# Graph attention with layer norm: first weights by chunk of four heads, weights turned by transposes, new orders on all engines, four graphs normalised on ScalarE

**Profile.** One profiled execution on the slowest core, in us unless ns is written; L12 is line 12 of the kernel. 1 busy time (PEld: TensorE's weight loads), 2 busy tenths in 40 slices (PEclk: granted clock), 3 DMA queues, 4 the chain that ended last, 5 costly groups with the idle time before them and its releaser, 6 DMA issues.

```text
span 98.9 us, 2741 instructions; the slowest of 8 cores (96.5 to 98.9 us)
## 1 busy us (share of the span) xinstructions
PE 87.5 (88%) x952; PEld 76.6 (77%) x952; DVE 64.4 (65%) x282; ACT 65.8 (67%) x242; POOL 59.5 (60%) x77
## 2 busy tenths in 40 slices
PE   5999399999999299999999999999999997999600
PEld 5988387888998188888788898999998895989400
DVE  0070373784996105984799165995899989959840
ACT  5330645499599999689556999879999994310000
POOL 2000000599155793999984999399188887844870
PEclk9999999999999999999999999999999999999975
DMA  1979979899800000000000000000000022021224
GB/s 49 285 219 259 237 229 333 298 99 231 329 40 3 0 7 0 0 0 0 7 0 7 0 0 0 13 0 3 0 7 0 0 86 80 0 106 60 80 83 159
DMA packets 3726, 8.18 MB, mean 83 GB/s; under 512 B 384, under 2 KB 1664, under 8 KB 3712
## 3 DMA queue, kind: packets, MB, share of 16 engines
q1 hardware_dynamic: 3712, 8.00, 28.1%
HBM read 6.42 MB, written 1.57 MB: 81 GB/s over the span
## 4 chain that ended last, share of the span: by engine, by line
PE 66%; DMA 9%; ACT 8%; POOL 4%; DVE 4%; issue 3%; SPq 1%; POOLq 1%; DVEq 0%
PE ps_proj L323 12%; PE ps_proj L325 10%; PE ps_proj L324 10%; PE ps_probsT L408 10%; DMA neg_scores<-w_first 9%; PE ps_scores L396 7%; PE ps_proj L432 5%; PE ps_o L415 5%; ACT probs L577 4%; PE ps_proj L340 3%; POOL rstd L265 2%; ACT xT_hi L605 2%; PE ps_o L340 2%; ACT probsT L586 1%; PE ps_probsT L340 1%
## 5 line engine op out<-in xcount | busy, mean ns | idle before, releaser
L577 ACT ACTIVATE probs<-neg_scores,neg_max 128x128 f32<-128x128 f32 x96 | 37.2, 391 | 1.3 <-DVE neg_max L722 1.3
L722 DVE CUSTOM_DVE_ANT_0 neg_scores<-ps_scores,adj_sb 128x128 f32<-128x128 f32 x96 | 21.0, 286 | 4.8 <-PE ps_scores L396 4.8
L577 ACT ACTIVATION_READ_ACCUMULATOR probs<-neg_scores,neg_max 128x1 f32 x96 | 18.3, 190 | 0.0
L586 ACT ACTIVATE probsT<-ps_probsT 128x512 f32<-128x512 f32 x24 | 14.0, 584 | 5.0 <-PE ps_probsT L408 5.0
L323 PE MATMUL ps_proj<-w_hi,xT_hi 128*128 128x384 f32 x48 | 17.4, 362 | 0.0
L240 POOL TENSOR_TENSOR folded<-neg_scores 128x512 f32<-128x512 f32 x12 | 15.4, 1285 | 2.7 <-DVE neg_max L722 2.7
L408 PE MATMUL ps_probsT<-ident,probs 128*128 128x128 f32 x96 | 14.7, 276 | 2.2 <-ACT probsT L586 2.2
L325 PE MATMUL ps_proj<-w_lo,xT_hi 128*128 128x384 f32 x48 | 16.2, 337 | 0.0
L324 PE MATMUL ps_proj<-w_hi,xT_lo 128*128 128x384 f32 x48 | 16.1, 336 | 0.0
L408 PEld LDWEIGHTS ps_probsT<-ident,probs 128*128 128x128 f32 x96 | 11.3, 140 | 4.8 <-ACT probs L577 2.6
L283 POOL TENSOR_TENSOR w_lo<-probsT,w_hi 128x1152 fp32r<-128x1152 f32 x1 | 2.7, 2677 | 16.9 <-ACT w_hi L614 16.9
(11 more groups left out here) (77 smaller groups left out, 161.5 us busy)
## 6 DMA issues: line engine op xcount, KB each, us to landing
xb<-x_rows SPq DMA_DIRECT2D x2, 768.0 KB, 18.2
out<-z SPq DMA_DIRECT2D x8, 192.0 KB, 1.9
neg_scores<-x_turned SPq DMA_DIRECT2D x3, 256.0 KB, 4.0
neg_scores<-w_first SPq DMA_DIRECT2D x3, 256.0 KB, 8.6
x_raw<-x_turned SPq DMA_DIRECT2D x1, 768.0 KB, 13.9
probsT<-w_v SPq DMA_DIRECT2D x1, 576.0 KB, 10.6
z<-w_o SPq DMA_DIRECT2D x1, 576.0 KB, 15.1
adj_sb<-adj SPq DMA_DIRECT2D x2, 256.0 KB, 12.3
```

The costliest lines, as they stand in the source:

```text
L577: ex = act.activation(probs[:, s % PROBS, j, :], neg_scores[n][:, h, :], ACT.Exp, bias=neg_max[n][:, h:h + 1], scale=-1.0, accum_out=prob_ ...
L586: act.activation(probsT[:, s % PROBS_T, :, :].rearrange("p j n -> p (j n)"), ps_probsT[:, :], ACT.Copy).then_inc(pT_done, 1)
L722: op = dve.tensor_tensor_reduce(neg_scores[n][:, h, :], ps_scores[j][:, i * N:(i + 1) * N], adj_sb[:, G, :], -2.0, NEG_INIT, ALU.add, ALU.min,
```

**Timings so far.**

- time, median of 3 runs: 100.78 us (100.32 to 100.78)
- profiled execution, its own time: 100.73 us
- its span on the slowest core (core 3): 98.9 us; other cores 96.5 to 98.6 us
- PE busy: 87.5 us, 88% of the span
- PE weight load busy: 76.6 us, 77%
- ScalarE (ACT) busy: 65.8 us, 67%
- VectorE (DVE) busy: 64.4 us, 65%
- GpSimd (POOL) busy: 59.5 us, 60%
- HBM read, written: 6.42 MB, 1.57 MB

**Computes.**

```python
# x [64,128,384], adj [64,128,128]; 12 heads of 32
q = (x @ Wq.T).reshape(b, n, 12, 32)
k = (x @ Wk.T).reshape(b, n, 12, 32)
v = (x @ Wv.T + bv).reshape(b, n, 12, 32)
bias = (adj + adj)[:, None]
scores = einsum('bqhd,bkhd->bhqk', q, k) * 384 ** -0.5 + bias
row_nonzero = any(scores != 0, axis=-1, keepdims=True)
scores = where(row_nonzero, scores, -inf)
p = nan_to_num(softmax(scores, axis=-1))
out = einsum('bhqk,bkhd->bqhd', p, v).reshape(b, n, 384) @ Wo.T + bo
y = x + out
result = (y - mean(y)) / sqrt(var(y) + 1e-5)
```

**Change tried.** The first two chunks of Wq and Wk columns come as six loads of 128 KB, ordered by the chunk of four heads and then by the chunk of the contraction, in place of three loads of 256 KB; adj's first half is loaded ahead of the third chunk's weights. The projections of chunk 0 are complete before those of chunk 1, with the first scores between them, and the second group of warm-up matmuls is gone. VectorE writes the head weights out to 32 columns a head, and TensorE turns them by one transpose a cell, where four matmuls against the identity did it before. GpSimd takes over the low part of the third chunk's weights. ScalarE normalises graphs 3 to 6, VectorE graph 7, GpSimd graphs 0 to 2. The lists of all engines are in a new order.

```diff
-FIRST_WARM, SECOND_WARM = 10, 4
+WARM = 10
...
-        def first_columns(w, c):
-            return w[:, 0:2, c, 0:2 * P]
+        def chunk_columns(w, t, c):
+            return w[:, 0:2, c, t * P:(t + 1) * P]
 
         def third_columns(w):
             return w[:, 0:2, :, 2 * P:C]
+
...
+
+        def normalised(G):
+
+            if G < ACT_FIRST:
+                return normed, G + 1
+            return (act_normed, G - ACT_FIRST + 1) if G < GRAPHS - 1 else (last_normed, 1)
...
-            def load_first(c):
-                sp.dma_start(w_first_raw[:, c], w_first[c]).then_inc(w_first_loaded[c], DMA)
+            def load_w(t, c):
+                sp.dma_start(w_qk_raw[:, t, c], w_qk[t, c]).then_inc(w_loaded[t][c], DMA)
...
             for c in range(CK):
                 load_x0(c)
-                load_first(c)
+                load_w(0, c)
+            for c in range(CK):
+                load_w(1, c)
+            load_adj(0)
             sp.dma_start(w_third_raw, w_third).then_inc(w_third_loaded, DMA)
-            load_adj(0)
             sp.dma_start(wv_raw, w_v).then_inc(wv_loaded, DMA)
...
+            def w_third_low():
+                pool.wait_ge(w_third_hi, 1)
+                pool.tensor_tensor(third_columns(w_lo).rearrange("p n c m -> p (n c) m"),
+                                   w_third_raw.rearrange("p n c m -> p (n c) m"),
+                                   third_columns(w_hi).bitcast(FP32).rearrange("p n c m -> p (n c) m"),
+                                   ALU.subtract).then_inc(w_third_split, 1)
...
                 pool.wait_ge(eps_done, G + 1)
+                if G >= ACT_FIRST + 2:
+                    pool.wait_ge(act_normed, G - ACT_FIRST - 1)
                 pool.tensor_tensor(rstd[n][:, :], var_eps[n][:, :], minus_half[:, :], ALU.pow).then_inc(rstd_done, 1)
-                if G >= GRAPHS - 2:
+                if G == GRAPHS - 1:
                     return
                 pool.wait_ge(rstd_done, G + 1)
-                pool.tensor_scalar(shift[:, :], mean_var[n][:, 0:1], -1.0, rstd[n][:, 0:1], ALU.mult, ALU.mult)\
+                pool.tensor_scalar(shift[n][:, :], mean_var[n][:, 0:1], -1.0, rstd[n][:, 0:1], ALU.mult, ALU.mult)\
                     .then_inc(shift_done, 1)
+                if G >= ACT_FIRST:
+                    return
                 pool.wait_ge(shift_done, G + 1)
-                pool.tensor_scalar(z_sb[:, G % Z, :], z_sb[:, G % Z, :], rstd[n][:, 0:1], shift[:, 0:1],
+                pool.tensor_scalar(z_sb[:, G % Z, :], z_sb[:, G % Z, :], rstd[n][:, 0:1], shift[n][:, 0:1],
                                    ALU.mult, ALU.add).then_inc(normed, 1)
...
-            def project_first():
-
...
+            def project_first(t, c):
+
+                def part(kind, w, x, start, stop):
+                    return pe.matmul(bank_of((kind, 0, t))[:, :], w[:, 0 if kind == "q" else 1, c, t * P:(t + 1) * P],
+                                     x[:, 0, c, :], start=start, stop=stop)
+
+                pe.wait_ge(x_high, c + 1)
+                pe.wait_ge(w_high, w_count(t, c))
+                part("q", w_hi, xT_hi, c == 0, False)
+                part("k", w_hi, xT_hi, c == 0, False)
+                pe.wait_ge(x_split, c + 1)
+                part("q", w_hi, xT_lo, False, False)
+                part("k", w_hi, xT_lo, False, False)
+                pe.wait_ge(w_split, w_count(t, c))
+                q = part("q", w_lo, xT_hi, False, c == CK - 1)
+                k = part("k", w_lo, xT_hi, False, c == CK - 1)
+                if c == CK - 1:
+                    q.then_inc(q_ready, 1)
+                    k.then_inc(k_ready, 1)
...
                 for s in range(BURST * b, BURST * (b + 1)):
                     probs_times_v(ps_o, s)
 
             def turn_cell_weights(bank, i):
 
-                for j in range(RG):
-                    head = weight[:, i * RG + j:i * RG + j + 1].to_broadcast([P, D])
-                    mm = pe.matmul(bank[j * D:(j + 1) * D, i * N:(i + 1) * N], head, ident[:, :], start=True, stop=True,
-                                   tile_position=(0, j * D))
-                return mm
+                return pe.transpose(bank[:, i * N:(i + 1) * N], weight_rows[:, i * P:(i + 1) * P], ident[:, :])
...
             pe.wait_ge(zeros_set, 1)
-            warm_up(FIRST_WARM)
-            project_first()
+            warm_up(WARM)
+            project_first(0, 0)
+            project_first(0, 1)
+            project_first(0, 2)
+            project_first(1, 0)
             scores(0)
+            project_first(1, 1)
+            project_first(1, 2)
+            turn_probs(0)
             project_q(0, 2)
+            scores(1)
             project_k(0, 2)
-            turn_probs(0)
-            scores(1)
             project_v(0)
             turn_probs(1)
             project_v(1)
+            scores(2)
             turn_probs(2)
             project_v(2)
             turn_probs(3)
+            project_k(1, 0)
+            turn_probs(4)
+            project_q(1, 0)
+            turn_probs(5)
             project_v(3)
-            turn_probs(4)
-            turn_probs(5)
+            turn_probs(6)
+            project_q(1, 1)
+            turn_probs(7)
+            scores(3)
+            burst_times_v(0)
             turn_weights(0)
-            burst_times_v(0)
-            scores(2)
-            project_q(1, 0)
-            turn_probs(6)
-            project_k(1, 0)
-            turn_probs(7)
-            project_q(1, 1)
             turn_probs(8)
-            scores(3)
+            project_q(1, 2)
             project_k(1, 1)
             turn_probs(9)
+            project_k(1, 2)
+            turn_probs(10)
             turn_weights(1)
+            scores(4)
             burst_times_v(1)
-            project_q(1, 2)
-            turn_probs(10)
-            project_k(1, 2)
             turn_probs(11)
+            turn_weights(2)
             project_v(4)
             turn_probs(12)
-            scores(4)
+            burst_times_v(2)
+            scores(5)
             turn_probs(13)
-            turn_weights(2)
-            burst_times_v(2)
             project_v(5)
             turn_probs(14)
+            project_out(0)
+            turn_probs(15)
             project_v(6)
-            turn_probs(15)
+            turn_probs(16)
             project_v(7)
-            turn_probs(16)
-            scores(5)
             turn_probs(17)
-            project_out(0)
-            turn_probs(18)
             turn_weights(3)
             burst_times_v(3)
+            turn_probs(18)
+            project_out(1)
             turn_probs(19)
-            project_out(1)
+            project_out(2)
             turn_probs(20)
-            project_out(2)
-            turn_probs(21)
             turn_weights(4)
             burst_times_v(4)
+            turn_probs(21)
+            project_out(3)
             turn_probs(22)
-            project_out(3)
+            project_out(4)
+            turn_probs(23)
             turn_last_weights(0)
+            turn_last_weights(1)
             last_times_v(0)
-            turn_probs(23)
-            project_out(4)
-            turn_last_weights(1)
             last_times_v(1)
             project_out(5)
             project_out(6)
...
+            def normalise(G):
+                n = G % 2
+                act.wait_ge(shift_done, G + 1)
+                act.activation(z_sb[:, G % Z, :], z_sb[:, G % Z, :], ACT.Identity, bias=shift[n][:, 0:1],
+                               scale=rstd[n][:, 0:1]).then_inc(act_normed, 1)
+
+            x0_high(0)
+            w_high_part(0, 0)
+            x0_high(1)
+            w_high_part(0, 1)
+            x0_high(2)
+            w_high_part(0, 2)
+            w_high_part(1, 0)
+            w_high_part(1, 1)
+            w_high_part(1, 2)
+            keep_q(0, 0)
             w_third_high()
-            keep_q(0, 0)
+            exponentials(0)
             keep_q(0, 1)
-            act.wait_ge(wv_loaded, DMA)
-            act.activation(w_hi[:, 2, :, :], wv_raw, ACT.Copy).then_inc(wv_high, 1)
-            exponentials(0)
+            wv_high_parts()
             exponentials(1)
+            exponentials(2)
             keep_q(0, 2)
             copy_probs(0)
...
             exponentials(23)
             copy_probs(22)
+            copy_probs(23)
             copy_last_weights(0)
-            copy_probs(23)
             copy_last_weights(1)
+            normalise(3)
+            normalise(4)
+            normalise(5)
+            normalise(6)
...
+                if done > 1:
+                    dve.wait_ge(weight_done, done - 1)
                 dve.reciprocal(recip[:, heads], prob_sum[n][:, heads]).then_inc(recip_done, 1)
                 dve.wait_ge(recip_done, done)
                 dve.wait_ge(nonzero_done, b + 1)
                 if b and part == 0:
                     dve.wait_ge(weight_turned, b)
```

(230 more changed lines are left out.)

51 lines of the change are left out of this document (24 added, 27 removed).

**After the run.** Change in run time: -7.5%.

The changed kernel takes 92.94 us (median of 4 runs, 92.80 to 93.39), against 100.78 us before: ratio 0.925, 95% interval 0.919 to 0.932, 7.84 us less. The forecast was 96.1 us, 4.7 us less, with a range from 93.3 us: the direction was right, the gain 1.7 times the forecast, and the time just under the range. The profiled executions are 100.73 and 93.39 us, 7.34 us apart, and their spans 98.9 and 91.6 us, 7.3 us apart. Some executions took longer at a lower granted clock on some cores, up to 108.87 us for the kernel before; the medians and ranges given in this document leave them out.

The account below looks back on a forecast made before the run. Bounds: the wait for first weights, then TensorE's in-order queue, at times held up by ScalarE. Gains 3.6 + 0.5 + 2.1 + 0.7 = 6.9 us, less 2.2, leave 4.7 us: 96.1 us, between 93.3 and 99.8 us.

Parts of the forecast that it names:

- The head weights: TensorE's bursts: four 128x128 transposes at 0.44 us replace 32 narrow matmuls at 1.01 us, taking 3.6 us from a full queue.
- The deduction for ScalarE: At 64 to 78 us ScalarE is busy 13.0 of 14 us, so faster TensorE partly waits; 2.2 us taken off.
- the same four terms: Whole kernel: head weights 3.6, start 0.5, hole 2.1 and end 0.7 us, together 6.9 us.
- The hole: TensorE's idle 2.15 us at 28 to 36 us, filled by first scores coming about 3 us earlier; 2.1 us gained.
- the rival of the prediction: Start: without second warm-up TensorE idles between chunks, its clock falls, adding 5.5 us, for 101.6 us; slower given 0.07.
- The start: First weights: chunk-wise loading allows twelve matmuls before the last chunk, as before; TensorE's own queue gains an estimated 0.5 us.
- The end: Tail: GpSimd's queue held the last graph's variance from 94.53 to 95.24 us; ScalarE's normalising gives back 0.7 us.

Follow-up runs that it names:

- the first loads in pairs: Changed kernel, each contraction chunk loading x, then weights of heads 0 to 3 and 4 to 7, not all of heads 0 to 3 first: 94.88 us.
- the first test of the early scores: Changed kernel, first scores put back behind both chunks of projections, first probability transposes behind the third chunk, in TensorE's order alone: 99.78 us.
- the second: Changed kernel, first scores late in TensorE's order, with ScalarE keeping the second q before the first exponentials and VectorE's list matched: 94.92 us.

**Why the prediction had the direction and fell short by 3.2 us.**

The main cause of the 7.84 us: TensorE's in-order queue sets the time from the first weights to the last projection, and in the profiled spans that stretch lost 5.88 us, in two nearly equal parts. 2.95 us are matmul work that went away when four transposes replaced 16 narrow matmuls a burst (32 records in the trace); 2.93 us are gaps in the queue that the change closed; no run takes apart which of its new orders closed them. With the narrow turns put back into the changed kernel, this stretch took 2.5 us longer on every core, the 2.95 us less a gap of 0.43 us that closed, and the kernel 95.98 us, 3.04 us more.

**The head weights: forecast 3.6 us, measured 2.95 us.** The mechanism was right, and the term a little large: it summed the turns alone, and the step from one kind of matmul to the next takes time that the turns' own rows do not show. The products of probabilities and v, for one, took 0.87 us behind the narrow turns and 1.01 us behind transposes or scores.

**The deduction for ScalarE: forecast 2.2 us given back, measured nothing. This is the step that failed.** The prediction read ScalarE's 13.0 of 14 us at 64 to 78 us as a limit that a faster TensorE would run into, and named the last head weights, which are now turned together behind the last probabilities. In the old order part of the saving is indeed lost: with the transposes alone the kernel before gained only 1.1 us, ScalarE went to 14.00 of 14 us, and TensorE waited 0.5 and 1.0 us for head weights, where it had waited 0.7 us. In the new order nothing is lost: after the start TensorE's only wait of note is 0.3 us, for GpSimd. The last head weights cost nothing either: from the end of the last exponential to the issue of the last matmul it is 10.4 us before and 8.0 us after. ScalarE did not become much faster (from the first exponential's start to the last one's end 62.8 us before and 62.0 us after, on the profiled cores), but it starts earlier. Its first exponential, in the timelines of the kernel before and after:

```profile
19.48 0.40 ACT L577 ACTIVATE probs<-neg_scores,neg_max 128x128 f32<-128x128 f32 x1 [1.25 <-DVE neg_max L722]
```

```profile
15.89 0.40 ACT L611 ACTIVATE probs<-neg_scores,neg_max 128x128 f32<-128x128 f32 x1 [1.47 <-DVE neg_max L772]
```

Of these 3.6 us the first weights' arrival gives 0.87 us, the scores between the two groups of projections the rest, 2.7 us. But this lead does not explain why nothing was given back. With the first scores late again, and the lists of the other engines arranged for it, the first exponential began as late as in the kernel before, counted from the point with 24 start-up matmuls to go (7.9 to 8.0 us behind it against 7.96 us; 5.24 us after the change), and TensorE waited 1.6 us for a copy of q near 24 us, but for ScalarE nowhere after 30 us. That wait returned 1.6 us of the 2.7 us to ScalarE; the remaining 1.1 us cost nothing. So the rest of the new order must do its part to keep ScalarE off the path; which part of it does, no run takes apart, and the cause stays open there. One part can be read in the diff: the first of the last head weights is now turned behind the last transposes of probabilities and one more output projection, where TensorE stood 0.7 us for it before. The sum without the deduction, 6.9 us, would have given 93.9 us; the same four terms as measured add up to 7.3 us, the difference of the spans.

**The hole, TensorE idle near 32 us in the kernel before: forecast 2.1 us, measured 2.93 us with the smaller gap at 83 us, which the sum left out.** The hole itself had 2.49 us by the pitch of the matmuls, a little more than the row of busy time shows. That earlier first scores fill it is shown in part at most. With the scores late again, and the lists of the other engines arranged for it, 1.6 us of waiting came back, and the kernel took 94.9 us; but TensorE waited for a copy of q that ScalarE made one cell's exponentials later than in the kernel before, and hardly for probabilities, at most 0.25 us where it had been 2.2 us. The rival that the later orders fill the hole is therefore not excluded.

**The clock: the rival of the prediction was half clock at the start, 101.6 us.** It did not come: TensorE waits 1.1 and 1.2 us between the chunks, its granted clock stays at 1.00, and its matmuls at 10.65 us and later keep their pitch of 0.23 us. It was no idle fear: with the first loads in pairs one core of eight fell to the level of 1.2 GHz at 9.9 us, behind a wait of 1.95 us, and from the third weights to the last projection it took 0.6 us longer than the others. The prediction missed that the clock counted on the other side. In the kernel before four cores of eight fell to the level of 1.2 GHz behind the hole at 32 us, which cost each 1.6 us and kept them within 0.6 us of the slowest core; filling the hole took that away too. Had the falls stayed, the slowest core's gain would have been bounded by theirs.

**The start, with weights loaded by chunk of heads: forecast 0.5 us, measured 0.87 us on the slowest cores and none in the median of the cores (9.34 before, 9.33 us after, at 24 matmuls to go).** Either figure of the slowest cores is that of a single late one, so that the 0.87 us may be chance: the next core stood at 9.69 us before and at 9.89 us after. Loading by chunk of heads does not start TensorE's remaining work sooner. It lets the new order begin in time: with the loads in pairs, the changed kernel took 94.9 us, 1.9 us more, on another chip.

**The end, with ScalarE normalising four graphs: forecast 0.7 us, measured 0.55 us.** GpSimd's queue was the limit, as the timeline before showed: with graphs 3 to 6 back on GpSimd the changed kernel took 94.6 us, 1.7 us more. That is more than the forecast's term, and GpSimd then also normalises graph 6, which VectorE did in the kernel before: 0.66 us just ahead of the last variance. GpSimd is still close behind the path. Its last variance waits only 0.37 us for VectorE, and the page's chain of the kernel after puts 16% of the span on GpSimd, 4% before.

The single undoings do not add up (3.0, 2.0, 1.9 and 1.7 us are 8.6 us against 7.84 us), which parts that lean on each other would do, as the loads and the early scores may; no run undoes two of them at once.

**What to carry to other kernels.**

When the longest queue is made shorter, the busy share of the next engine does not tell whether it will hold the queue up: ScalarE was busy 13.0 of 14 us before the change and 13.1 of 14 us after it, and the same change of the turns was worth 2.5 us of TensorE's stretch in the new order and 1.2 us in the old one. Ask what the queue would wait for, and what other work can stand ahead of that item. Look at every core of a profile: a hole of 2.1 us cost its own length on four cores, and 1.6 us more on the other four, where the clock fell behind it. And when an order is put back on one engine for a test, put back what the other engines' lists owe it, or the test measures its own new wait: 3.3 us for q in the first test of the early scores, and perhaps still the 1.6 us in the second.

**What the runs showed of the hardware.**

The same hole of 2.10 us was followed by half clock on some cores and not on others of one execution: four of eight in the kernel before, five of eight with the transposes in their place. A wait of 3.3 us, with the first scores put back on TensorE alone, was followed by it on all eight cores; waits of 1.5 to 1.6 us, with the scores late on all engines, on two of the five cores that had them in one piece; waits of 1.1 and 1.2 us between the first chunks of the changed kernel on none. With the first loads in pairs a wait of 1.95 us at the start was followed by it on one core, and waits of 2.2 to 2.4 us on three others were not. So within these executions the length of a wait alone did not tell. The stretch at half clock cost 1.6 us behind the 2.10 us hole.

The third weights' landing followed the bytes asked for ahead of them: 1.41 MB in place of 1.15 MB, with the first loads in pairs, moved the start of the third group of start-up matmuls by 1.7 us in the median, on another chip. Within one execution that start differs by about 2 us from core to core (8.6 to 10.7 us after the change, 10.2 to 12.0 us with the loads in pairs), and the core with the latest one is the slowest core of either profile.
